# Two layers of gated attention and feed-forward: the second layer's bias moved off TensorE, filler products in the waits of the routing stage, shared sums taken in two halves

### What does this kernel compute?

```python
x = x + tanh(g_xattn[0]) * cross_attention_0(layernorm(x), ctx)   # 16 heads of 8, 8 batches of 128 rows, 128 wide
# feed-forward 0: weights mixed per batch by a gate g
h = relu(x @ gate_w1.T + gate_b1); g = (h @ gate_w2.T + gate_b2).mean(axis=1)          # [8 batches, 8]
mW1 = W1 + einsum('be,efh->bfh', g, TW1);  mb1 = b1 + g @ Tb1
mW2 = W2 + einsum('be,ehf->bhf', g, TW2);  mb2 = b2 + g @ Tb2
u = gelu(einsum('bsh,bfh->bsf', x, mW1) + mb1[:, None, :])
ffn0 = einsum('bsf,bhf->bsh', u, mW2) + mb2[:, None, :]
x = x + tanh(g_ffn[0]) * ffn0                      # x in ffn0 is layernorm(x)
x = x + tanh(g_xattn[1]) * attention_1(layernorm(x), ctx)         # one head, causal, with padding
# feed-forward 1: each row goes to the one of 16 experts with the largest logit, beside a shared expert
shared = silu(x @ w_gate.T) * (x @ w_up.T) @ w_down.T
x = x + tanh(g_ffn[1]) * (shared + expert_of_row(sigmoid(logit) * x))   # x in it is layernorm(x)
```

### What does the change do?

- The bias. One product in `mix` time gives the bias of all eight batches as 8 rows; VectorE scales it by the gate into `bias_rows`. GpSimd sends it to DRAM, brings it back spread over 128 partitions (into `bias_all`, the space of `xn`), and adds it to all of `x` at once; `x2(0)` waits for that. The fifth product of every `ffn(b)` and the copy `g_rows` are gone.
- 24 products of the identity with itself (`keep_warm`) stand between the steps of TensorE's list, from before `x2_T(6)` to before `logits(6)`. They write to `bank[3]`; `x2_T` of the last two batches and `x3_T` use bank 2 instead of it.
- The shared sums lie two to a bank. Those of batches 0 to 3 are added before the first expert tiles are copied and those of 4 to 7 after `tile_copy(1)`; TensorE waits for them later, in `tile_hidden(0)` and `tile_down(0)`, and one product that stood ahead of the tiles is gone.
- Rows carry the number `s * 8 + b` in place of `b * 128 + s`, so that `y_tok` is read back with longer contiguous pieces. The read of the loop count moves from after tile 11 to after tile 7, and a semaphore increment before every scatter is left to the loop's scatter alone.

```diff
-    LOOPS_AT = FIXED - 4
+    LOOPS_AT = 7
...
+        g_ones = sb("g_ones", [E0 + 1, B])
+        gT = g_ones[0:E0, :]
+        bias_rows = sb("bias_rows", [B, D])
+        bias_all = xn
-        g_rows = sb("g_rows", [E0 + 1, B, P])
...
-        SHARED = [(0, 0, 2, 3), (1, 0, 5, 0), (0, 1, 6, 7), (1, 1, 1, 4)]
-        SHARED_OUT = (2, 3, 5, 0, 6, 7, 1, 4)
+        SHARED = [(0, 0, 3, 2), (1, 0, 5, 0), (0, 1, 6, 7), (1, 1, 1, 4)]
+        SHARED_OUT = (2, 2, 3, 3, 6, 6, 7, 7)
-        y_by_row = y_tok.rearrange("(b s) d -> s b d", b=B)
+        y_by_row = y_tok.rearrange("(s b) d -> s b d", b=B)
...
+        def x2_bank(b):
+            return 2 + b % 2 if b < B - 2 else 2
...
-            pool.iota(x_rows[:, :, D:D + 1].bitcast(I32), [[P, B], [0, 1]], base=0, channel_multiplier=1
+            pool.iota(x_rows[:, :, D:D + 1].bitcast(I32), [[1, B], [0, 1]], base=0, channel_multiplier=B
...
-            pool.wait_ge(sem["g_made"], 1)
-            pool.wait_ge(sem["g_mixed"], 1)
-            pool.wait_ge(sem["consts_made"], 3)
-            pool.tensor_copy(g_rows[0:E0, :, :], gT[:, :].unsqueeze(2).to_broadcast([E0, B, P])
-                             ).then_inc(sem["g_rows_made"], 1)
+            pool.wait_ge(sem["bias_made"], 1)
+            pool.dma_start(bias_dram, bias_rows[:]).then_inc(sem["bias_out"], 16)
+            pool.wait_ge(sem["bias_out"], 16)
+            pool.wait_ge(sem["xn2_T"], B)
+            pool.dma_start(bias_all[:].rearrange("p b d -> p (b d)"),
+                           bias_dram.rearrange("(o b) d -> o (b d)", o=1).partition_broadcast(P)).then_inc(sem["bias_spread"], 16)
+            pool.wait_ge(sem["bias_spread"], 16)
+            pool.wait_ge(sem["x1_made"], B)
+            pool.wait_ge(sem["xn2_made"], B)
+            pool.tensor_tensor(x[:], x[:], bias_all[:], ALU.add).then_inc(sem["bias_added"], 1)
...
-                pool.wait_ge(sem["y_ready"], ready)
-                pool.sem_inc(sem["scatter_begun"], 1)
...
+                    v.tensor_scalar(bias_rows[:], bank[7][0:B, P:2 * P], tgate[0:B, 2:3], None, ALU.mult
+                                    ).then_inc(sem["bias_made"], 1)
...
+                if b == 0:
+                    v.wait_ge(sem["bias_added"], 1)
...
             def add_shared(b):
-                v.wait_ge(sem["shared_out"], b + 1)
-                v.scalar_tensor_tensor(out=x[:, b, :], in0=bank[SHARED_OUT[b]][:, 0:P],
+                v.wait_ge(sem["shared_out"], 4 if b < 4 else B)
+                at = b % 2 * P
+                v.scalar_tensor_tensor(out=x[:, b, :], in0=bank[SHARED_OUT[b]][:, at:at + P],
...
-            for b in range(B):
+            for b in range(4):
                 add_shared(b)
...
             tile_copy(0)
             tile_copy(1)
+            for b in range(4, B):
+                add_shared(b)
...
+            def keep_warm(n):
+                keep_busy(n, bank[3][:, 0:P])
...
                 for f in range(FC):
-                    mm(o, uT[:, b, f, :], mW2T[:, b, f, :, :].rearrange("p q r -> p (q r)"), start=(f == 0), stop=False)
-                mm(o, g_rows[:, b, :], tb2[:], start=False, stop=True).then_inc(sem["ffn_out"], 1)
+                    n = mm(o, uT[:, b, f, :], mW2T[:, b, f, :, :].rearrange("p q r -> p (q r)"), start=(f == 0), stop=(f == FC - 1))
+                n.then_inc(sem["ffn_out"], 1)
...
             scores1(5)
+            keep_warm(1)
             x2_T(6)
             p1_T(3)
             xn4_T(1)
+            keep_warm(1)
             scores1(6)
             attn(3)
             logits(1)
+            keep_warm(2)
             p1_T(4)
+            keep_warm(2)
             xn4_T(2)
...
             logits(3)
+            keep_warm(2)
             p1_T(6)
+            keep_warm(2)
             xn4_T(4)
+            keep_warm(2)
             ranks(0)
+            keep_warm(2)
             attn(6)
...
-            pe.wait_ge(sem["acc_made"], 4)
-            for _ in range(1):
-                mm(bank[3][:, 0:2 * P], ident[:], w_t[:, WG:WG + 2, :], start=True, stop=True)
-
-
             wait_in_turn(pe, EXPERTS_IN)
-            pe.wait_ge(sem["acc_made"], B)
...
                 pe.wait_ge(sem["tile_T_out"], t + 1)
+                if t == 0:
+                    pe.wait_ge(sem["acc_made"], 4)
...
                 pe.wait_ge(sem["tile_act"], t + 1)
+                if t == 0:
+                    pe.wait_ge(sem["acc_made"], B)
```

More of the change, by code:

```diff
@@ L69, in flamingo_gated_blocks @@
         sorted_rows = nc.dram_tensor("sorted_rows", (E1 * REGION + P, ROW), F32, kind="Internal").ap()
+        bias_dram = nc.dram_tensor("bias_dram", (B, D), F32, kind="Internal").ap()
         y_tok = nc.dram_tensor("y_tok", (B * S, D), F32, kind="Internal").ap()
@@ L148, in flamingo_gated_blocks @@
         h_sum = sb("h_sum", [P, B])
-        gT = sb("gT", [E0, B])
+        g_ones = sb("g_ones", [E0 + 1, B])
+        gT = g_ones[0:E0, :]
+        bias_rows = sb("bias_rows", [B, D])
+        bias_all = xn
         gates_o = sb("gates_o", [P, P])
         gate_bias = sb("gate_bias", [P, 1])
-        g_rows = sb("g_rows", [E0 + 1, B, P])
         g_col = sb("g_col", [P, B])
@@ L229, in flamingo_gated_blocks @@
             projected x1_made xn2_made xn2_T xn2_T_out gate_hidden gate_summed
-            gate_out g_made g_spread g_mixed mb1_made g_rows_made mixed mixed_out hidden gelu_made ffn_out x2_made
+            gate_out g_made g_spread g_mixed mb1_made bias_made bias_out bias_spread bias_added mixed mixed_out hidden gelu_made ffn_out x2_made
             var3_ready rstd3_ready rstd3_pool x2_T x2_T_out wq_centred last_T_out mb1_out router_centred bq_spread scores1 max1_made probs1 rden1_made probs1_T probs1_T_out
@@ L494, in _ @@
             pool.tensor_scalar(w_t[:, WO, :], w_t[:, WO, :], tgate[:, 0:1], None, ALU.mult).then_inc(sem["wout_scaled"], 1)
-            pool.memset(g_rows[:], 1.0).then_inc(sem["consts_made"], 1)
+            pool.memset(g_ones[:], 1.0).then_inc(sem["consts_made"], 1)
             pool.memset(ones_b[:], 1.0).then_inc(sem["consts_bf16"], 1)
@@ L588, in _, with scatter_rows @@
                 ).then_inc(sem["rows_sorted"], 16)
-            def scatter_rows(rows, token, ready, done):
-                pool.wait_ge(sem["y_ready"], ready)
-                pool.sem_inc(sem["scatter_begun"], 1)
+            def scatter_rows(rows, token, done):
                 pool.indirect_dma_start(
@@ L600, in _ @@
             for t in range(FIXED):
-                scatter_rows(y_out[t], sorted_in[:, t, D:D + 1], t + 1, sem["y_scattered"])
+                pool.wait_ge(sem["y_ready"], t + 1)
+                scatter_rows(y_out[t], sorted_in[:, t, D:D + 1], sem["y_scattered"])
                 if t == LOOPS_AT:
@@ L605, in _ @@
             with pool.Fori(1, loops + 1) as i:
-                scatter_rows(y_out[FIXED], token_x[:, 0:1], FIXED + i, sem["x_scattered"])
+                pool.wait_ge(sem["y_ready"], FIXED + i)
+                pool.sem_inc(sem["scatter_begun"], 1)
+                scatter_rows(y_out[FIXED], token_x[:, 0:1], sem["x_scattered"])
         @block.scalar
@@ L767, in x2_T_out @@
                 act.wait_ge(sem["x2_T"], b + 1)
-                A(xnT[:, b, :], bank[2 + b % 2][:, 0:P], ACT.Copy).then_inc(sem["x2_T_out"], 1)
+                A(xnT[:, b, :], bank[x2_bank(b)][:, 0:P], ACT.Copy).then_inc(sem["x2_T_out"], 1)
             def x3_T_out(b):
@@ L772, in x3_T_out @@
                     act.wait_ge(sem["x3_T"], b - B + 3)
-                    A(x3T[b % 2][:], bank[2 + b % 2][:, P:2 * P], ACT.Copy).then_inc(sem["x3_T_out"], 1)
+                    A(x3T[b % 2][:], bank[2][:, P:2 * P], ACT.Copy).then_inc(sem["x3_T_out"], 1)
             def xn4_T_out(b):
@@ L1349, in _, with keep_busy @@
             BUSY = {("cT", 0): 6, ("cT", 1): 1, ("xn", 0): 3}
-            def keep_busy(n):
+            def keep_busy(n, to=bank[2][:, 0:P]):
                 for _ in range(n):
-                    mm(bank[2][:, 0:P], ident[:], ident[:], start=True, stop=True)
+                    mm(to, ident[:], ident[:], start=True, stop=True)
+            def keep_warm(n):
+                keep_busy(n, bank[3][:, 0:P])
             def run_group(what, j):
@@ L1577, in _ @@
                         n = mm(bank[7][:, f * B:(f + 1) * B], tb1[:, col(f)], gT[:], start=True, stop=True)
-                    n.then_inc(sem["mb1_out"], 1)
+                    pe.wait_ge(sem["consts_made"], 3)
+                    mm(bank[7][0:B, col(1)], g_ones[:], tb2[:], start=True, stop=True).then_inc(sem["mb1_out"], 1)
             pe.wait_ge(*pre_emptied("m", 1))
@@ L1594, in _ @@
             pe.wait_ge(sem["vh_scaled"], 1)
-            pe.wait_ge(sem["g_rows_made"], 1)
             def ranks(q):
@@ L1618, in shared_half @@
                           start=True, stop=True)
-            FIRST_HALF = [(w, to, half) for w, to in ((WG, 2), (WU, 3), (WG + 1, 5), (WU + 1, 0)) for half in range(2)]
```

(15 more changed lines are left out.)

### What does the profiler show before the change?

One profiled execution on the slowest core, in us unless ns is written; L12 is line 12 of the kernel. 1 busy time (PEld: TensorE's weight loads), 2 busy tenths in 40 slices (PEclk: granted clock), 3 DMA queues, 4 the chain that ended last, 5 costly groups with the idle time before them and its releaser, 6 DMA issues.

```text
span 186.8 us, 4094 instructions
## 1 busy us (share of the span) xinstructions
PE 167.3 (90%) x1373; PEld 128.6 (69%) x1373; DVE 125.8 (67%) x357; ACT 95.0 (51%) x325; POOL 75.9 (41%) x133
## 2 busy tenths in 40 slices
PE   6999998799999979999999999987989989999740
PEld 6555564465665656759999888865656679999530
DVE  3599989667898888455843258777664758866403
ACT  2186767648788765360047765654423524444310
POOL 6190899952241741170000000573664004666720
PEclk9999999969999999999999999995556999999955
DMA  5988979998899999899940000000110620023125
GB/s 158 281 225 181 115 95 117 121 138 143 143 266 329 309 296 349 357 405 374 371 157 0 0 0 4 0 0 2 32 59 23 147 86 8 22 75 83 38 83 153
DMA packets 27751, 26.82 MB, mean 144 GB/s; under 512 B 3201, under 2 KB 22056, under 8 KB 27730
## 3 DMA queue, kind: packets, MB, share of 16 engines
q1 hardware_dynamic: 24354, 24.32, 52.0%
q10 hardware_dynamic: 2608, 1.18, 2.3%
q0 software_dynamic: 768, 1.06, 1.9%
HBM read 16.12 MB, written 10.69 MB: 144 GB/s over the span
## 4 chain that ended last, share of the span: by engine, by line
PE 77%; DVE 8%; POOL 6%; DMA 3%; issue 2%; ACT 1%; POOLq 0%; SPq 0%; DVEq 0%; ACTq 0%
PE pair_T L1344 8%; PE bank L1344 8%; PE bank L1440 6%; PE bank L1642 4%; PE bank L1804 4%; PE bank L1569 4%; PE pair_T L1804 4%; PE pair_T L1569 4%; PE bank L1468 4%; PE bank L1587 3%; PE bank L1813 3%; PE bank L1617 3%; PE bank L1353 2%; PE bank L1435 2%; POOL pad_f L518 2%
## 5 line engine op out<-in xcount | busy, mean ns | idle before, releaser
L664 ACT ACTIVATE probs<-bank,neg_max 128x128 f32<-128x128 f32 x128 | 36.1, 378 | 7.3 <-DVE neg_max L1012 7.2
L1012 DVE TENSOR_REDUCE neg_max<-bank 128x4 f32<-128x512 f32 x32 | 20.6, 689 | 4.6 <-PE bank L1440 4.6
L595 POOL DMA_INDIRECT y_tok<-tw,early x15 | 14.8, 984 | 18.5 <-DVE tw L1292 12.2
L1007 DVE COPY keys<-pair_T 128x1024 f32<-128x1024 f32 x15 | 18.2, 1214 | 1.6 <-PE pair_T L1344 1.3
L1440 PE MATMUL bank<-keys,xnT 32*128 32x512 f32 x64 | 18.0, 640 | 1.2 <-POOL keys L450 1.2
L1344 PE MATMUL pair_T<-ident,probs 128*128 128x128 f32 x128 | 17.6, 283 | 0.1
L1344 PEld LDWEIGHTS pair_T<-ident,probs 128*128 128x128 f32 x128 | 15.1, 147 | 1.7 <-DVE keys L1007 0.9
L736 ACT ACTIVATE tw<-bank,mb 128x128 f32<-128x128 f32 x32 | 9.0, 371 | 14.1 <-PE bank L1587 14.1
L570 POOL TENSOR_TENSOR var_ln<-mv,eps 128x1 f32<-128x1 f32 x5 | 0.9, 190 | 35.0 <-DVE mv L899 35.0
L457 POOL TENSOR_TENSOR var_ln<-mv,eps 128x1 f32<-128x1 f32 x8 | 1.5, 188 | 24.2 <-DVE mv L899 24.2
L585 POOL DMA_INDIRECT sorted_rows<-x_rows,slot_i x8 | 8.0, 998 | 8.1 <-issue 4.9
(11 more groups left out here) (266 smaller groups left out, 409.2 us busy)
## 6 DMA issues: line engine op xcount, KB each, us to landing
sorted_rows<-empty_rows SPq DMA_DIRECT2D x16, 520.0 KB, 3.9
tw<-in_L_ffn_TW SPq DMA_DIRECT2D x16, 256.0 KB, 6.3
gate_up<-in_L_ffn_gate_up_proj SPq DMA_DIRECT2D x8, 512.0 KB, 4.9
down<-in_L_ffn_down_proj SPq DMA_DIRECT2D x4, 512.0 KB, 5.3
early<-sorted_rows SPq DMA_DIRECT2D x1, 715.0 KB, 5.1
early<-sorted_rows SPq DMA_DIRECT2D x8, 65.0 KB, 1.9
early<-in_mask_Bx1xSxS_ik SPq DMA_DIRECT2D x2, 256.0 KB, 4.9
early<-in_L_ffn_W SPq DMA_DIRECT2D x2, 256.0 KB
```

The lines of the kernel that those rows point to most:

```text
L595: pool.indirect_dma_start(out=y_tok, in_=rows, in_offset=None, bounds_check=B * S - 1, oob_is_err=False, out_offset=bass.IndirectOffsetOnA ...
L664: i = A(probs[u % 4][:, h, :], bank[score_bank(u)][:, h * P:(h + 1) * P], ACT.Exp, bias=neg_max[:, u, h:h + 1])
L1007: v.tensor_copy(probsT[q % 2].rearrange("p h t -> p (h t)"), pair_T[:]).then_inc(sem["probs_T_out"], 1)
L1012: v.tensor_reduce(neg_max[:, u, :], in_bank(score_bank(u)), X, ALU.max, negate=True).then_inc(sem["max_made"], 1)
```

### How long did it take before?

| | |
|---|---|
| time, median of 3 | 189.06 us (lowest 188.45) |
| the profiled execution's own time, its span | 188.49 us, 186.8 us |
| TensorE busy | 167.3 us (90%) |
| VectorE busy | 125.8 us (67%) |
| ScalarE busy | 95.0 us (51%) |
| GpSimd busy | 75.9 us (41%) |
| mean granted TensorE clock | 0.921 of full speed |
| chain that ended last, by engine | TensorE 77%, VectorE 8%, GpSimd 6%, DMA 3% |

### What did the forecast say?

TensorE was taken to bound the kernel where the change acts, its clock at 0.50 from about 127 to 143 us. Savings of 2 + 4 + 0.8 + 1.2 = 8 us from 189.06 us gave 181.1 us, range 177.8 to 185.8 us.

### Did it help?

New time over old: 0.950, so faster.

| | before | changed |
|---|---|---|
| time, median | 188.75 us (188.04 to 189.06 and once 310.78, 4 runs) | 179.60 us (178.24 to 184.03, 4 runs) |
| ratio to before | 1 | 0.950 (95% interval 0.941 to 0.959) |
| the profiled execution: its time, its span | 188.49 us, 186.8 us | 180.14 us, 178.3 us |
| TensorE busy | 167.3 us | 159.7 us |
| mean granted TensorE clock | 0.921 | 0.970 |

Measured again on another occasion, beside experiment 5, the changed kernel took 180.58 us and the kernel before 187.78 us, a ratio of 0.964 (0.957 to 0.971). So the gain was 9.2 us once and 7.2 us once. Every time is the median of all executions, while every ratio compares only the faster executions of the two kernels, so the two need not agree to the last digit.

What follows compares the result with a forecast made beforehand.

Steps and rivals of the forecast that it cites:

- a total of 8 us: Whole kernel: savings of 2 + 4 + 0.8 + 1.2 us, from 189.06 us to 181.1 us.
- 2 us for the bias: `ffn` stage: eight bias products are 3.3 us; VectorE leads for part of it, so 2 us saved.
- the transfers were no risk: Before `ffn`: two bias transfers of 3 to 6 us each and an addition end near 100 to 104 us, before first use.
- 4 us for the fillers: About 127 to 143 us: 24 fillers keep the 2.4 GHz level through most of it, saving 4 us.
- The case to the other side: Thinner stage before the fillers lets the clock fall anyway; fillers at 0.44 us give 192.7 us; slower by over 2%: 0.04.
- 0.8 us for the shared sums: Experts' start: without the last shared addition and copy on the chain, and without the spare product, 0.8 us saved.
- 1.2 us at the end of the kernel: Kernel's end: `y_tok` loads in longer pieces save 0.8 us, lighter scatters 0.4 us.

Runs made afterwards that it cites:

- experiment 5: Kernel before with only the bias off TensorE and the fillers; shared sums, row numbers, loop count and increments as before; 181.54 us, ratio 0.964 to before.

### Why was the prediction right, and which of its terms were not?

**Right: the direction, and a total of 8 us.** The forecast was 181.1 us. The change took the median from 188.75 us to 179.60 us, 9.2 us less, and on another occasion from 187.78 us to 180.58 us, 7.2 us less; the two profiled spans differ by 8.5 us. The main causes are two and of like size: the bias product taken off TensorE, 3.9 to 4.0 us, and the filler products that keep TensorE at 2.4 GHz, 4.5 us. With the bias product alone put back the kernel took 184.06 us, with the fillers alone taken out 184.41 us, and with both undone 187.86 us, a ratio of 1.000 (0.995 to 1.005) to the kernel before, which took 186.83 us beside these. Nothing else in the change shows in whole times. In the profiles the shared sums show, with 0.9 us by the start of the experts; of this and all the rest together 0.35 us reached the end with both main parts undone, and 0.84 us with both kept.

**Mis-sized: 2 us for the bias; it is 4.0 us.** The step was that eight products are 3.3 us, and that VectorE, at 3.97 of 5.00 us, would take the lead for part of this once they are gone. From the start of the stage to a mark behind its last product (the third `x3`, an addition on VectorE) the kernel took 15.34 us with the products and 11.35 to 11.38 us without them, in every profile of either kind. The 3.97 us came from one window at the dense end of the stage. The stage as a whole reads otherwise (length, busy us of TensorE, weight loads, VectorE, ScalarE and GpSimd, granted clock; before, then the changed kernel up to the same step):

```profile
108.00:121.80 13.80, 13.80 (x100) 12.02 (x100) 9.85 (x38) 8.39 (x33) 3.06 (x6) 1.00 0.01 1
```

```profile
108.00:118.20 10.20, 9.85 (x85) 9.39 (x85) 9.05 (x39) 8.07 (x32) 2.77 (x6) 1.00 0.01 2
```

VectorE was busy 9.85 of 13.80 us, so the stage could lose up to 3.95 us before VectorE was full. That this is also what went is a coincidence: now VectorE is busy 9.05 of 10.20 us, 1.15 us short of full, and TensorE, with 9.85 us, is still the fuller. The gain was set by the work taken away. A further cut on TensorE could win an estimated 1 us or so before VectorE leads. Part of VectorE's idle time had been waits for TensorE, most of it for the very products that went (the waits of VectorE before, 108 to 122 us: us in total, times, longest; L1643 is the bias product, and 3.1 us of the first row are the wait for the stage's first result):

```profile
DVE x L1122 <- PE bank L1643: 4.6, 4, 3.1
DVE x L1143 <- PE bank L1671: 0.6, 1, 0.6
DVE c L1132 <- PE pair_T L1655: 0.3, 1, 0.3
```

Without that first wait they come to 2.4 us, and in the changed kernel to 0.2 us. The price of one product was low as well: 0.41 us by the chain, times eight 3.3 us, against 0.50 us by the stage. The rest lies in the products ahead of it, as the fourth batch shows (TensorE's start us, us, instruction; first with the bias product alone put back, then the changed kernel):

```profile
111.86 1.06 PE L1653 MATMUL bank<-early,tw 128*128 128x128 f32 x8
112.84 0.48 PE L1654 MATMUL bank<-tb,g_rows 9*128 9x128 f32 x2
113.26 0.49 PE L1666 MATMUL bank<-cT,xnT 128*128 128x128 f32 x2
```

```profile
110.16 1.06 PE L1664 MATMUL bank<-early,tw 128*128 128x128 f32 x8
111.06 0.39 PE L1677 MATMUL bank<-cT,xnT 128*128 128x128 f32 x2
```

From start to start, the four products with 128 rows (two records each) take 0.98 us when the bias product comes next and 0.90 us when it does not, and the bias product takes 0.42 us: 0.50 us in all. Why the four take longer is not shown.

A bias product has 9 rows on the partitions. The Trainium skill, TensorE: Matmul & The Clock Gate, section "Why this matters for your kernels", has it that a single product with 32 rows takes the same time as one with 128. Here one with 9 rows between products with 128 took more than that, 0.50 us against 0.22 us (0.90 us for four), and the measurement decides. The records' own lengths, 321 ns against 279 ns in the mean, overlap their neighbours' and hide this.

**Right: the transfers were no risk.** The transfers and the addition were forecast to end near 100 to 104 us; they ended at 101.81 us, ahead of the first use at 107.95 us. The second transfer, 512 KB, took 5.8 us from issue to landing. The Trainium skill, DMA: Bandwidth & Descriptors, section "Anatomy of one DMA — SWDGE (gpsimd) path", gives a fit of 2.0 us and the bytes over 436 GB/s, by which it would be an estimated 3.2 us; here other transfers ran beside it, which fill the space of the sorted rows in DRAM (DMA share 1.00 of the 16 engines from 90 to 95 us, 0.54 from 95 to 100 us), and the measurement decides.

**Right, and close in size: 4 us for the fillers; it is 4.5 us.** Without fillers the granted clock fell to 0.50 about 16 us after `ffn(0)` began and came back 17 us later, as long as in the kernel before. With them it stayed at 1.00. The first six cost next to nothing where they stand. That can be read at the fifth `x3`, which has six of the 24 fillers ahead of it and comes before the clock falls: with the bias on TensorE it stands 18.96 us behind `ffn(0)` with fillers and 18.86 us without, and with the bias off TensorE 15.00 us and 14.88 us, so six of them cost 0.10 to 0.12 us. What the other 18 cost is not shown apart; it is inside the 4.5 us. 3.47 us of the gain are in the routing and the rest, to 4.40 us, is in the shared products behind it, which the low clock had still reached when there were no fillers. The case to the other side, that the clock falls all the same and 24 fillers at 0.44 us stand in TensorE's way for 192.7 us, did not come; in the changed kernel even the last gaps, TensorE busy 0.48 and 0.63 us of the two microseconds from 130 to 132 us, did not bring it down.

**Close: 0.8 us for the shared sums; it is 0.9 us.** With the old sums put back the first tile's transpose starts 0.90 us later. The chain enters the experts through the first tile's copy on ScalarE (143.00 us) and no longer through the last four additions, and the loads of the sorted rows did not become the next bound.

**Failed: 1.2 us at the end of the kernel; it is none.** The step was that longer contiguous pieces shorten the loads of `y_tok` and lighter scatters bring the end nearer. The load on the chain took 3.87 us, before 3.33 us, and with the row numbers alone put back 3.89 us, so the longer pieces did not shorten it. From the first tile to the end the changed kernel took 35.61 us, the kernel before 35.19 us, and with the old scatters, loop count, row numbers and shared sums put back 35.55 us. What made the loads longer, the earlier read of the loop count or the increments that are gone, is open. By the profiles the terms came to 4.0 + 4.5 + 0.9 - 0.4 - 0.3 = 8.7 us where 2 + 4 + 0.8 + 1.2 = 8 us were forecast. The errors, +2 us on the bias and -1.6 us at the end, nearly cancelled; that the sum came so near was luck.

**Left out: 0.3 us.** `ffn(0)` starts 0.31 us later. That is not the clock's doing: from the start of the last product that reads `kT`, ahead of the mixing, to `ffn(0)` it is 24.17 us in the three profiled kernels without the one product that makes all biases at once, and 24.48 to 24.49 us in the five with it. This product stands in the mixing, on TensorE (the chain after):

```profile
86.20 0.31 PE bank L1601 x2
```

### What carries over to other kernels?

Where one engine is full, take the busy time of the engine beside it over the whole stage, not from its densest window: the gap between that and the stage's length bounds what a cut on the full engine can win before the other leads. Here the gap was 3.95 us, and a cut of 4.0 us was won whole, as VectorE's own busy time fell by 0.8 us with it. A product with few rows can cost more than a whole one, here 0.50 us against 0.22 us; a bias that is the same for all rows can be spread by transfers under earlier work, if its result is known early enough (here 18 us ahead). And where a stage with many short waits brings TensorE's clock down, filler products in those waits can be nearly free: six of them cost 0.10 us where that could be read alone, and the 24 won 4.5 us net in the profiles compared.

### What did the runs show of the hardware that was not expected?

- TensorE's granted clock fell to 0.50 without a long gap ahead of it. Without the fillers the longest gap in the three microseconds before the fall was 0.48 us, and TensorE was busy 0.96, 0.37 and 1.00 us of them; with the fillers, busy 4.96 of the 5 us from 120 to 125 us, it did not fall. The Trainium skill, TensorE: Matmul & The Clock Gate, section "What's actually happening", lets the clock follow how busy the engine has been and calls the 1.2 GHz state idle; here it came to an engine that was busy most of the time. What sets the bound is not shown by these runs: in the changed kernel the clock also stayed up through two microseconds with TensorE busy 0.48 and 0.63 us.
- The clock also falls for some three microseconds in the first attention, near 38 us in three of the eight profiles, near 70 us in four and not at all in one, and this moves everything behind it (`ffn(0)` starts between 104.99 and 107.81 us in five profiles whose code up to there differs in the row numbers alone). Counted from a mark behind that place, the stages repeat within 0.03 us.
- Of the four last loads, of 128 KB each, the one on the chain took the same time in pieces of 512 bytes and of 1,024 bytes (3.89 us and 3.87 us).
